# Re-timing the side work of an attention and mixture-of-experts block

## The edit

All side items are given other slots, and the 16 scatters of a batch other steps. Nothing is computed differently. (In the new `SENT`, group numbers 4 and 5 mean groups 0 and 1 of the following batch.) After the last group, 8 scatters of the third batch are left instead of 12.

```diff
-SIDE = {"base": (0, 24), "turn": (0, 32), "project": (1, 0), "xf": (2, 36), "logits0": (3, 4), "logits1": (3, 8), "ranks": (3, 28), "count": (3, 30)}
+SIDE = {"base": (0, 16), "turn": (0, 22), "project": (0, 30), "xf": (2, 28), "logits0": (2, 32), "logits1": (2, 36), "ranks": (3, 18),
+        "count": (3, 20)}
-SENT = {(0, 3): (4, 2), (0, 4): (6, 2), (0, 5): (8, 2), (0, 6): (10, 1), (1, 3): (11, 2), (1, 4): (13, 1), (1, 5): (14, 2)}
+SENT = {(3, 5): (0, 2), (3, 6): (2, 1), (3, 7): (3, 2), (3, 8): (5, 1), (3, 9): (6, 2),
+        (4, 3): (8, 2), (4, 4): (10, 2), (4, 5): (12, 2), (4, 6): (14, 1), (5, 3): (15, 1)}
 # SyncE
-                    if (r, slot) == (2, 8):     # store_mid
+                    if (r, slot) == (1, 32):
-                    if (r, slot) == (2, 34):    # copy_rows
+                    if (r, slot) == (2, 28):
-                    if (r, slot) == (3, 4):     # store_xf
+                    if (r, slot) == (2, 32):
 # GpSimd
-                    if q >= 0 and r == 1 and s == 4:    # root(pool, 0, ...)
+                    if q >= 0 and r == 1 and s == 0:
-                    if q >= 0 and r == 2 and s == 4:    # root(pool, 1, ...)
+                    if q >= 0 and r == 2 and s == 2:
-                    if q >= 0 and r == 2 and s == 6:    # row_scale
+                    if q >= 0 and r == 2 and s == 4:
-                    if q >= 0 and r == 3 and s >= 8:
-                        rows_sent(q, 2 * (s - 8), 2)
-                    if q >= 1 and (r, s) in SENT:
-                        rows_sent(q - 1, *SENT[r, s])
+                    if q >= 0 and (r, s) in SENT:
+                        rows_sent(q, *SENT[r, s])
+                    if q >= 1 and (r + NG, s) in SENT:
+                        rows_sent(q - 1, *SENT[r + NG, s])
...
-                rows_sent(LAST - 1, 4, 6)
+                rows_sent(LAST - 1, 8, 4)
                 root(pool, 0, A)
                 root(pool, 0, Z)
-                rows_sent(LAST - 1, 10, 6)
+                rows_sent(LAST - 1, 12, 4)
 # ScalarE
-                        c, t = 2 * q + i, slot - 24 - 6 * i
+                        c, t = 2 * q + i, slot - 10 - 6 * i
                         if r == 1 and 0 <= t < NT:
                             normalize(act, 0, c, at_rows(c), at_rows(c), [t])
-                        if r == 2 and 0 <= t < NT:
-                            norm_rows(act, c, [t])
-                    if (r, slot) == (3, 12):
+                        if r == 2 and 6 <= t < 6 + NT:
+                            norm_rows(act, c, [t - 6])
+                    if (r, slot) == (3, 1):
                         exps(act, q)
 # VectorE: the `if at == (...)` keys, old -> new
-  proj_stats (1, 6), (1, 12)   shift 0 (1, 22)   add_mid (2, 0), (2, 2)     mid_stats (2, 4), (2, 8)
+  proj_stats (0, 34), (0, 38)  shift 0 (1, 6)    add_mid (1, 24), (1, 27)   mid_stats (1, 33), (2, 2)
-  shift 1, row_var_of (2, 20)  route2_a..d (3, 15), (3, 17), (3, 20), (3, 22)
+  shift 1, row_var_of (2, 12)  route2_a..d (3, 4), (3, 6), (3, 9), (3, 11)
```

More of the change, by code:

```diff
@@ L1591, in side @@
                         prepare(dve)
+                    if at == (0, 34):
+                        proj_stats(dve, 2 * q)
+                    if at == (0, 38):
+                        proj_stats(dve, 2 * q + 1)
                     if at == (1, 6):
[L1593 to L1596, removed]
                         shift(dve, 0, 2 * q)
                         shift(dve, 0, 2 * q + 1)
-                    if at == (2, 0):
+                    if at == (1, 24):
                         add_mid(dve, 2 * q)
+                    if at == (1, 27):
+                        add_mid(dve, 2 * q + 1)
+                    if at == (1, 33):
+                        mid_stats(dve, 2 * q)
                     if at == (2, 2):
[L1602 to L1605, removed]
                         mid_stats(dve, 2 * q + 1)
-                    if at == (2, 20):
+                    if at == (2, 12):
                         shift(dve, 1, 2 * q)
@@ L1610, in side @@
                         row_var_of(dve, q)
-                    if at == (3, 15):
+                    if at == (3, 4):
                         route2_a(dve, q)
-                    if at == (3, 17):
+                    if at == (3, 6):
                         route2_b(dve, q)
-                    if at == (3, 20):
+                    if at == (3, 9):
                         route2_c(dve, q)
-                    if at == (3, 22):
+                    if at == (3, 11):
                         route2_d(dve, q)
```

## The computation

```python
x = x + LN(attention(LN(x)))       # 4 batches x 1024 rows x 128, 16 heads of 8, causal, RoPE, GELU on q, k, ckv
x = x + LN(ffn(LN(x)))
def attention(x):                  # gelu(rope(x@wqr+bqr)), same for k; v = gelu(x@wkv+bkv) @ wv + bv
    scores = einsum('bhqd,bhkd->bhqk', q, k) / sqrt(8); scores[causal] = -inf
    return (softmax(scores) @ v) @ wo + bo
def ffn(xf):                       # 4096 rows
    probs = softmax((LN(xf) * s + b) @ gate_w.T); top-2 of 8 experts, weights normalised
    return swiglu(xf, sWg, sWu, sWd) + sum_e w[:, e] * swiglu(xf, Wg[e], Wu[e], Wd[e])
```

## Where the time went without the edit

| | before |
|---|---|
| profiled execution's own time / its span | 836.47 us / 834.7 us |
| mean granted TensorE clock | 0.927 |
| PE busy | 675.2 us (81%) |
| DVE busy | 613.5 us (74%) |
| ACT busy | 502.2 us (60%) |
| POOL busy | 323.7 us (39%) |

### Its profile

The page is one execution under the profiler, slowest core; times in us unless marked ns, Lnnn a source line. Parts: engine busy times, 40 slices in busy tenths (PEclk is TensorE's granted clock), DMA queues, the critical chain, the costliest instruction groups (busy, mean ns, idle before and its releaser), DMA issues. The chain is left out here.

```text
span 834.7 us, 17250 instructions
## 1 busy us (share of the span) xinstructions
PE 675.2 (81%) x6112; PEld 326.5 (39%) x6112; DVE 613.5 (74%) x1264; ACT 502.2 (60%) x1048; POOL 323.7 (39%) x437
## 2 busy tenths in 40 slices
PE   5877379999988988998889898978789897299900
PEld 2332023333333333333334333323468776278700
DVE  5999669888878888778888878884465675156467
ACT  2655046877776887576877676878555443144423
POOL 3776112222212231364332355332652267555513
PEclk9997579999999999699999999999899999599965
DMA  5546370121032124042034032007013123442173
GB/s 136 155 150 164 104 176 2 49 48 49 22 54 48 32 53 90 8 102 58 17 65 98 12 100 61 31 16 221 30 52 106 33 74 90 130 122 71 54 200 88
DMA packets 88784, 66.18 MB, mean 79 GB/s; under 512 B 27727, under 2 KB 75248, under 8 KB 88702
## 3 DMA queue, kind: packets, MB, share of 16 engines
q1 hardware_dynamic: 75852, 52.14, 24.8%
q0 software_dynamic: 4352, 8.99, 3.3%
q10 hardware_dynamic: 8498, 3.97, 1.8%
HBM read 38.11 MB, written 24.46 MB: 75 GB/s over the span
## 5 line engine op out<-in xcount | busy, mean ns | idle before, releaser
L1383 ACT ACTIVATE expT<-ps 128x512 f32<-128x512 f32 (+1 forms) x640 | 325.0, 557 | 133.9 <-PE ps L1936 128.9
L325 DVE TENSOR_REDUCE block_max<-ps 128x8 f32<-128x1024 f32 x288 | 340.6, 1219 | 60.0 <-PE ps L310 39.7
L1909 PE MATMUL ps<-expT,vr 128*9 128x256 f32 (+1 forms) x2560 | 182.0, 366 | 17.8 <-ACT x_in L1356 14.8
L1936 PE MATMUL ps<-q_space,k_space 64*128 64x512 bf16 (+3 forms) x768 | 165.4, 335 | 9.9 <-DMA q_space<-negT 6.3
L1314 POOL TENSOR_SCALAR_AFFINE_SELECT expT<-expT 128x512 f32<-128x512 f32 x128 | 83.3, 663 | 205.6 <-ACT expT L1383 205.5
L310 PE MATMUL ps<-k_space,q_space 64*128 64x128 bf16 (+3 forms) x1152 | 134.8, 284 | 33.4 <-DVE block_max L325 22.9
L1936 PEld LDWEIGHTS ps<-q_space,k_space 64*128 64x128 bf16 x768 | 46.2, 94 | 152.9 <-ACT expT L1383 99.4
L1329 POOL DMA_INDIRECT expert_rows<-expT,tile_to x72 | 69.0, 958 | 70.4 <-ACT expT L1429 52.1
L1909 PEld LDWEIGHTS ps<-expT,vr 128*9 128x9 f32 x2560 | 42.3, 89 | 101.2 <-issue 47.6
L310 PEld LDWEIGHTS ps<-k_space,q_space 64*128 64x128 bf16 x1152 | 50.2, 96 | 73.4 <-DVE block_max L325 56.8
L746 POOL DMA_INDIRECT sorted_rows<-rows,places x64 | 63.0, 985 | 17.5 <-issue 16.9
(11 more groups left out here) (222 smaller groups left out, 938.7 us busy)
## 6 DMA issues: line engine op xcount, KB each, us to landing
expT<-sorted_rows SPq DMA_DIRECT2D x72, 65.0 KB, 1.9
q_parts<-parts SPq DMA_DIRECT2D x24, 128.0 KB, 2.3
k_parts<-parts SPq DMA_DIRECT2D x24, 128.0 KB, 2.3
q_space<-q_parts SPq DMA_DIRECT2D x32, 96.0 KB
k_space<-k_parts SPq DMA_DIRECT2D x32, 96.0 KB
v_ones<-v_st SPq DMA_DIRECT2D x8, 288.0 KB, 2.9
vr<-v_ones SPq DMA_DIRECT2D x16, 144.0 KB
q_space<-q_parts SPq DMA_DIRECT2D x32, 64.0 KB
```

Source lines behind the costliest of these rows:

```text
L325: nc.vector.reduce_max(bm[:, g % 2, 2 * f:2 * f + 2, at:at + 4], ps[:, 2 * odd:2 * odd + 2].rearrange("p h (n k) -> p h n k", k=P), AX_X). ...
L1383: act.activation(expT[:, (NS * g + s) % PTN, hh, 0:width], ps[:, B_S + n % S_RING, 0:width], ACT.Exp, scale=SCALE).then_inc(exp_ok, 1)
L1909: last = nc.tensor.matmul(ps[32 * hh:32 * hh + VW, B_O, at:at + n], vr[:, g % RING, kt, hh * VW:(hh + 1) * VW], expT[:, (NS * g + s) % PTN ...
L1936: last = nc.tensor.matmul(ps[:, B_S + n % S_RING, col:col + m], head_rows(kr, g, hh, slice(kt * P, (kt + 1) * P)), head_rows(qr, g, hh, sl ...
```

## Timing with the edit

The kernel now needs 1.8% more time.

The changed kernel takes 847.16 us, median of 10 runs (842.54 to 850.65), against 832.99 us before (828.34 to 834.38, 10 runs). The ratio is 1.0175, 95% interval [1.0148, 1.0203]: 14.2 us slower. The profiled execution took 845.43 us, its span is 843.7 us.

What follows compares the result with a forecast made beforehand. TensorE was taken to bound most stretches, VectorE those where side work piles up. The terms -3 + 3 - 1 - 1 - 1 gave about -3 us, so 829.5 us, range 820 to 840.

Steps and rivals of the forecast that it cites:

- TensorE loses about 1 us of a 2 us wait for GpSimd's root, 3 us in three batches: Third group, shift moved from slot 20 to 12: VectorE stands about 2 us, TensorE loses about 1 us, 3 us in three batches.
- Half of one 2 us hole comes back per batch: Groups with side work, where VectorE takes over from TensorE: each batch regains half of a 2 us hole, 3 us gained.
- A tighter hand-over at slot 6 of the second group costs something too: Second group, slot 6: VectorE's wait is somewhat less than the about 2 us at slot 12 of the third group.
- Four scatters fewer behind attention, and tiles that load earlier, are worth 2 us: Behind attention: four scatters fewer, 1.26 us each, counted as 1 us gained, and as much for tiles loading earlier.
- The clock gives 1 us back: Clock dip at 329 to 342.5 us: another order may spare or move it, 1 us of gain on average.
- The strongest way to the slower side: VectorE's full wait reaches TensorE in both hand-overs, some 4 us each batch, the clock falls behind one: 843 us.

## Looking back

### Why the prediction was wrong

The main cause that the runs show is step 4 of each batch's third group (slots 16 to 19): about half of the 14.2 us, or somewhat less. There TensorE now stands 1.64 us for VectorE, which it did not before, and 1.44 us instead of 0.68 for a copy by ScalarE. With the second shift moved from slot 12 to 16 and the row norms from slots 16-19 and 22-25 to 20-27, and nothing else, the step fell from 5.6 us at full clock to 3.1 and the kernel from 847.16 to 840.3 us. That is 6.9 us; each kernel against the runs of before taken beside it, the loss fell from 14.2 to 8.8 us. The intervals of the two ratios overlap, so the size is known only roughly; the step lengths are the firmer evidence. The rest goes with the low clock, whose cause stays open.

- **"TensorE loses about 1 us of a 2 us wait for GpSimd's root, 3 us in three batches."** This is the step that failed. The hand-over was found in the right place, but the step lost 2.5 us a batch at full clock, 7.5 us in three. VectorE's own idle time for the roots was only 1.07 us (0.25 and 0.82). Behind it VectorE still had four small operations on the roots' results and a 1.22 us maximum of the next bank pair, and TensorE, in order, stood 1.64 us. I forecast that two bank pairs of lead would absorb half of VectorE's wait; the trace shows TensorE waiting longer than VectorE did.
- **What was not in the sum: ScalarE.** The four row norms of 0.5 us moved into step 4, ahead of the copy that frees the output bank. TensorE stood 1.44 us for it, against 0.68 before the change and 0.63 with the norms and shift moved. ScalarE is busy only 60% of the span, and the sum put its load at nothing without a reason. With only the norms moved, step 4 took 4.6 us at full clock; with only the shift moved, 3.9; with both, 3.1.
- **"Half of one 2 us hole comes back per batch."** Hardly: at full clock the first group grew by 2.9 us, the second shrank by 1.1, the third apart from step 4 by 0.2, the fourth by 2.1: together 0.5 us shorter a batch. In the last batch the fourth group grew by 1.8 instead, in part at the low clock. The step that carries the projection (2.2 us without it) takes 4.9 in the first group now, and took 5.2 instead of 2.6 in the second before. And that step of the second group did not fall back to 2.6: it still takes 4.7 to 4.8 us. The forecast had VectorE with room at the end of the first group. The trace shows the projection's statistics, 1.4 us for the second of their two parts, ahead of the maxima that free TensorE's banks, and TensorE waiting 0.52 and 1.04 us for these. With the early half of the chain put back, on top of the mended step 4, the first two groups were 1.8 us shorter a batch at full clock and the third 2.1 longer, since the row statistics are back in it; the kernel took 837.4 us against 840.3.
- **"A tighter hand-over at slot 6 of the second group costs something too."** No: VectorE's shift there follows its maxima without a wait, and steps 1 and 2 took 3.3 and 2.5 us, before 3.2 and 2.9.
- **"Four scatters fewer behind attention, and tiles that load earlier, are worth 2 us."** They are worth nothing that shows: with the scatters put back the kernel took 845.6 us against 847.2, and the stretch behind attention 240.0 us against 240.3. The first root waited for VectorE anyway, as was said. Before the change that stretch took 243.0 us, so it did get 2.7 us shorter in the traces. But TensorE was idle there for 75.3 us against 75.2 and at the low clock for 57.0 us against 64.0: the difference goes with the clock.
- **"The clock gives 1 us back."** It took time. The mean granted clock over the runs was 0.921 in the changed kernel and 0.933 before (17 runs, timed beside later experiments). Within the runs of the changed kernel the time grows by 4.7 us for each 0.01 of clock lost. That 0.012 is then some 5 us, an estimate and a correlation. It can't simply be added to the loss in step 4: with both waits mended, TensorE's idle time in the twelve groups with side work fell from 42.9 to 35.8 us, below the 37.2 us of before, and its time at the low clock rose from 34.1 to 41.0 us (before 17.1). So fewer holes did not mean less low clock. With only the norms moved, the wait for VectorE in step 4 was followed by the low clock in one third group (behind 1.43 us) and not in another (behind 1.41 us).
- **The strongest way to the slower side** was named: both hand-overs paid in full and the clock falling behind one, 843 us. Of its parts the third group's hand-over and more low clock came, the second group's hand-over did not. The measured 847.16 lies beyond even that. The range ended at 840.

Two smaller things were found. In the changed kernel VectorE splits the expert weights from 575.3 to 584.1 us, on top of the masks of the last group's first steps, since in its fixed order it first waits for the logits at slots 32 and 36 of the group before (the second wait ends at 574.1 us). Four masks in a row took 6.93 us instead of about 2.5. Before the change the splitting ran from 557.3 to 565.5 us and met fewer masks: two of the group before the last took 1.21 and 2.03 us. With that work taken off the masks the last group fell from 27.4 to 25.5 us, but the median stayed, 837.4 us with and without.

What stays open is 5.4 us. With the hand-over mended, the early half put back and the weights moved, attention ended in the trace at 591.2 us (before 591.7), yet the kernel is slower by 0.66% [0.39, 0.93]. Its mean clock was 0.924 against 0.933; at the 4.0 us per 0.01 that its own runs show, that is some 3.3 us, an estimate. Which of the later slots brings the low clock on was not tried. The kernel with the shift alone moved showed no gain: its third groups were 0.8 to 2.8 us shorter, but its mean clock was 0.910 and it took 849.6 us.

### What to carry to other kernels

Before moving an item earlier, find on each engine what it now stands in front of. A wait of 1.1 us on VectorE became 1.6 us of TensorE, and 2 us of ScalarE work in front of one bank copy made TensorE's wait for it 0.8 us longer, on an engine that was 60% busy. Judge a schedule by the length of its steps at full clock, group by group, because moves that trade 2 to 3 us between groups cancel and the clock blurs their sum. A change that only moves work gains nothing if that work costs the bound engine the same where it lands.

### What the runs showed of the hardware

- The clock blurs small gains. It stood at one of two levels (1.2 and 2.4 GHz); at the low one the eight products of a half step took 1.04 us instead of 0.62. The kernel whose step 4 had become shorter by 1.7 us or more ran 2.4 us slower than the unmoved one, within the runs' spread, with 13.7 us of low clock in each of two fourth groups. One of these groups had the same first 10 us in both kernels (TensorE busy 7.75 and 7.80 us, full clock), and the clock then fell in one and not in the other.
- VectorE holds up GpSimd's masks. Alone a mask takes 0.63 us. Four masks that started while VectorE split the weights ended at 577.25, 580.42, 581.98 and 584.62 us, each 0.5 us after the end of the VectorE instruction that was running when it started (576.76, 579.92, 581.49 and 584.13 us): a cast, a subtraction, a cast and a subtraction. They took 1.41, 2.10, 1.61 and 2.68 us, and 0.63 to 0.71 with that work elsewhere. The Trainium skill, page "SBUF — State Buffer", section "Who interferes with whom", says that a VectorE instruction with two SBUF inputs contends with a GpSimd instruction that reads SBUF, and that the port pair which the two engines share is locked exclusively. The trace agrees for the two subtractions: both of their inputs and the mask's input lie in SBUF. The casts, with one input in SBUF, held the masks up in the same way.
